# Gamma and beta read from a PSUM bank, one bank for the adapter products, scales by column, and a new order of work

## The edit

Gamma and beta of all languages are loaded once, with a language on each partition. A 0/1 matrix of languages by batches is made on VectorE, and four small products give, for every batch, gamma and beta as columns, which ScalarE copies to SBUF. For each batch TensorE then transposes each of the four 128-long columns, broadcast to 128 columns, into bank 7, so that every partition there has the row; centring and normalising read it there. The adapter's hidden product moves to the bank of its output product, and so waits for the sums of the batch before. The scale of z is computed a column at a time, and its tiles are no longer strided. The first batch's tokens are loaded in halves. All lists of operations, of the engines and of the load queues, are laid out anew.

```diff
-        gam = [sb(f"gam{k}", [P, D]) for k in range(2)]
-        bet = [sb(f"bet{k}", [P, D]) for k in range(2)]
+        affine = sb("affine", [L, 2, D])
+        affineT = sb("affineT", [P, 2 * KD, B])
...
-        amz = [sb(f"amz{k}", [P, 2, 2])[:, :, 0] for k in range(2)]
-        sz = [sb(f"sz{k}", [P, 2, 2])[:, :, 0] for k in range(2)]
+        amz = [sb(f"amz{k}", [P, 2]) for k in range(2)]
+        sz = [sb(f"sz{k}", [P, 2]) for k in range(2)]
...
-        BANK_AD, BANK_DN, BANK_QT, BANK_UP, BANK_IN = 0, 1, 2, 3, 7
+        BANK_AD, BANK_DN, BANK_QT, BANK_UP, BANK_GB = 0, 1, 2, 3, 7
...
+        columns = bank(BANK_GB)[:, 0:2 * KD * B].rearrange("p (c b) -> p c b", b=B)
+        gam = bank(BANK_GB)[:, 0:D]
+        bet = bank(BANK_GB)[:, D:2 * D]
...
-                sp.dma_start(gam[par][:, :], t["gamma"][bass.ds(lang, 1), :].to_broadcast([P, D])) \
-                    .then_inc(s_ldgb[par], 16)
-                sp.dma_start(bet[par][:, :], t["beta"][bass.ds(lang, 1), :].to_broadcast([P, D])) \
-                    .then_inc(s_ldgb[par], 16)
+                sp.dma_start(affine[:, 0, :], t["gamma"]).then_inc(s_ldgb, 16)
+                sp.dma_start(affine[:, 1, :], t["beta"]).then_inc(s_ldgb, 16)
...
+            def load_first_tokens(p):
+                sp.dma_start(tokens(0)[:, 2 * p:2 * p + 2, :], x_tiles[0][:, 2 * p:2 * p + 2, :]).then_inc(s_ldx0[p], 16)
...
+            def choose_languages():
+                dve.wait_ge(s_langs, 16)
+                dve.wait_ge(s_rowof, 1)
+                dve.tensor_scalar(chosen[:, :], langs[:, :], row_of[:, 0:1], None, ALU.is_equal).then_inc(s_chosen, 1)
...
             def centre(b, p):
                 dve.wait_ge(s_nmean[p], b + 1)
-                dve.wait_ge(s_ldgb[b % 2], 32 * (b // 2 + 1))
+                dve.wait_ge(s_gb, b + 1)
                 wait(dve, s_z, pair(b, p - 1))
                 for k in range(2):
                     ins = dve.scalar_tensor_tensor(out=zg[:, k, :], in0=xx[p][:, k, :], scalar=nmean[p][:, k:k + 1],
-                                                   in1=gam[b % 2][:, :], op0=ALU.add, op1=ALU.mult)
+                                                   in1=gam, op0=ALU.add, op1=ALU.mult)
...
-                                                   in1=bet[b % 2][:, :], op0=ALU.mult, op1=ALU.add)
+                                                   in1=bet, op0=ALU.mult, op1=ALU.add)
...
-                dve.tensor_scalar(sz[p], amz[p], QEPS, 1.0 / QMAX, ALU.max, ALU.mult).then_inc(s_sz, 1)
+                for k in range(2):
+                    ins = dve.tensor_scalar(sz[p][:, k:k + 1], amz[p][:, k:k + 1], QEPS, 1.0 / QMAX, ALU.max, ALU.mult)
+                ins.then_inc(s_sz, 1)
...
+            def affine_rows(b):
+                if b == 0:
+                    pe.wait_ge(s_gbT, 1)
+                    pe.wait_ge(s_ldid, 16)
+                wait(pe, s_z, pair(b - 1, 1))
+                for c in range(2 * KD):
+                    ins = pe.transpose(bank(BANK_GB)[:, c * P:(c + 1) * P],
+                                       affineT[:, c, b:b + 1].to_broadcast([P, P]), id32[:, :])
+                ins.then_inc(s_gb, 1)
...
             def adapter_in(b):
                 par = b % 2
                 pe.wait_ge(s_ldT[par], 32 * (b // 2 + 1))
-                wait(pe, s_relu, b)
+                wait(pe, s_xx, pair(b - 1, 1))
...
-                    ins = pe.matmul(bank(BANK_IN)[0:A, :], cw1[par][:, k, :], xT[par][:, k, :],
+                    ins = pe.matmul(bank(BANK_AD)[0:A, :], cw1[par][:, k, :], xT[par][:, k, :],
                                     start=(k == 0), stop=(k == KD - 1))
```

More of the change, by code:

```diff
@@ L164, in build_program @@
         s_ldw2 = sems("s_ldw2", 2)
+        s_ldx0 = sems("s_ldx0", 2)
         s_ldx = sems("s_ldx", 2)
-        s_ldgb = sems("s_ldgb", 2)
+        s_ldgb = sem("s_ldgb")
+        s_langs = sem("s_langs")
+        s_rowof = sem("s_rowof")
+        s_chosen = sem("s_chosen")
+        s_gbc = sem("s_gbc")
+        s_gbT = sem("s_gbT")
+        s_gb = sem("s_gb")
         s_hmm = sem("s_hmm")
@@ L235, in bank_x @@
         def bank_x(b):
-            return BANK_IN if b == 0 else 0
+            return 0
         def bank_y(b):
-            return BANK_AD if b == 0 else 2
+            return BANK_GB if b == 0 else 2
         BANK_U = [3, 4, 7]
@@ L312, in before, with run @@
             return (sem_of[j - n], b + 1) if j >= n else (sem_of[j - n + m], b)
[L314 to L319, removed]
+        def run(first, slot2, ending):
+            first()
+            for s in range(3, B + 1):
                 slot2(s)
+            ending()
         x_tiles = t["x"].rearrange("b (t p) d -> b p t d", p=P)
@@ L405, in slot2 @@
             def slot2(s):
[L406 to L411, removed]
                 on(store2, s - 3, 1)
+                on(transpose2, s - 2, 0)
                 on(store2, s - 3, 2)
-                on(transpose2, s - 2, 0)
+                on(store2, s - 3, 3)
+                on(transpose2, s - 2, 1)
+                on(transpose2, s - 2, 2)
+                on(store2, s - 2, 0)
+                on(load2, s + 3)
+                on(transpose2, s - 2, 3)
             def load_ids():
@@ new lines, in first @@
+            def first():
+                load_first_tokens(0); load_langs(); load_table(); load_affine(); load_first_rows(); load_adapter(0)
+                load_weights(1); load_adapter(1); load_ids(); load_first_tokens(1); load_adapter(2); load_weights(2)
+                load2(0); load2(1); load_weights(3); load_adapter(3); load_taps(); transpose1(0, 0); load_adapter(4)
+                transpose1(0, 1); load_adapter(5); transpose1(0, 2); transpose1(0, 3); transpose1(1, 0)
+                transpose1(1, 1); load_adapter(6); transpose1(1, 2); transpose1(1, 3); transpose1(2, 0)
+                transpose1(2, 1); load_adapter(7); transpose1(2, 2); transpose1(2, 3); transpose1(3, 0)
+                transpose1(3, 1); transpose1(3, 2); transpose1(3, 3); transpose1(4, 0); transpose1(4, 1)
+                transpose1(4, 2); transpose1(4, 3); transpose1(5, 0); transpose1(5, 1); transpose1(5, 2)
+                transpose1(5, 3); transpose1(6, 0); transpose1(6, 1); transpose1(6, 2); load2(2); transpose1(6, 3)
+                transpose1(7, 0); load2(3); transpose1(7, 1); transpose1(7, 2); transpose1(7, 3); transpose2(0, 0)
+                load2(4); transpose2(0, 1); transpose2(0, 2); store2(0, 0); load2(5); transpose2(0, 3)
@@ L451, in _, with ending @@
+            def ending():
+                store2(6, 1); transpose2(7, 0); store2(6, 2); transpose2(7, 1); store2(6, 3); transpose2(7, 2)
+                store2(7, 0); transpose2(7, 3); store2(7, 1); store2(7, 2); store2(7, 3)
+            run(first, slot2, ending)
             sp.wait_ge(p_st[0], 32 * B)
@@ L455, in _, with load_first_weights, load_identity, load_bias_rows @@
         def _(act):
[L456 to L465, removed]
+            def load_first_weights():
+                act.dma_start(raw[0].rearrange("p (k h) -> p k h", k=KD),
+                              t["w1a"].rearrange("(k p) h -> p k h", p=P)).then_inc(s_raw[0], 16)
+            def load_identity():
+                act.dma_start(id32[:, :], t["ident"]).then_inc(s_ldid, 16)
+            def load_bias_rows():
+                act.wait_ge(s_b1z, 1)
+                for i in range(3):
+                    r = 32 * (i + 1)
+                    act.dma_start(b1row[r:r + 3, :], t["b1a"].rearrange("(o p) k -> o (p k)", o=1).to_broadcast([3, H])) \
+                        .then_inc(s_ldb1, 16)
+            def load_bias2():
+                act.dma_start(b2f[:, :], t["b2a"].to_broadcast([P, D])).then_inc(s_ldb2, 16)
             act.wait_ge(s_ones, 1)
@@ L516, in adapter_hidden, with affine_columns @@
                 wait(act, s_admm, pair(b - 1, 1))
-                act.activation(hT[0:A, :], bank(BANK_IN)[0:A, :], ACT.Relu, bias=cb1[b % 2][:, 0:1]) \
+                act.activation(hT[0:A, :], bank(BANK_AD)[0:A, :], ACT.Relu, bias=cb1[b % 2][:, 0:1]) \
                     .then_inc(s_relu, 1)
+            def affine_columns():
+                act.wait_ge(s_gbc, 1)
+                act.activation(affineT[:, :, :], columns, ACT.Copy).then_inc(s_gbT, 1)
             def squares(b, p):
@@ L675, in _ @@
-            run(opening, slot1, closing, slot2)
+                on(last_tap, s - 1, 5)
+                on(last_tap, s - 1, 6)
+                on(last_tap, s - 1, 7)
+                on(round2, s - 2, 0)
+                on(lead_scales, s)
+                on(silu, s - 2, 2)
+                on(lead_q, s)
+                on(lead, s + 1, 0)
+                on(round2, s - 2, 1)
+                on(last_tap, s, 0)
+                on(last_tap, s, 1)
+                on(silu, s - 2, 3)
+                on(lead, s + 1, 1)
@@ new lines, in slot2, with first @@
+                on(evacuate, s + 1, 0)
+                on(last_tap, s, 2)
+                on(round2, s - 2, 2)
```

(121 more changed lines are left out.)

412 lines of the change are left out of this document (130 added, 282 removed).

## The computation

```python
# x [8, 512, 256]; H = 1024; language_ids, subject_id: one number a batch
def cond0(x, ids, W1, b1, W2, b2, gamma, beta):        # adapter and layer norm
    h = relu(einsum('bsh,bha->bsa', x, W1[ids]) + b1[ids][:, None, :])
    x = x + einsum('bsa,bah->bsh', h, W2[ids]) + b2[ids][:, None, :]
    normed = (x - mean(x)) * rsqrt(var(x) + 1e-5)
    return normed * gamma[ids][:, None, :] + beta[ids][:, None, :]
def bitlinear(x, W, b):       # W ternary by its mean, x rounded to 8 bits by its absmax
    xs = clip(max(abs(x), -1), 1e-5); xq = round(x * 127 / xs) * xs / 127
    return xq @ Wq.T + b
def ffn0(x): return bitlinear(gelu(bitlinear(x, W1, b1)), W2, b2)
def cond1(x, ids, weight, bias): return einsum('bnh,boh->bno', x, weight[ids]) + bias[ids]
def ffn1(x): # the same rounding, a depthwise convolution of 3 taps between, then silu
    return bitlin(silu(conv1d(bitlin(x, w1)) + conv_b), w2)
x = x + ffn0(cond0(x, ids0, ...)); x = x + ffn1(cond1(x, ids1, ...))
```

## Where the time went without the edit

| | before |
|---|---|
| time, median of 3 | 319.86 us (319.39 to 322.47) |
| span of the profiled execution | 319.6 us |
| VectorE busy | 276.6 us (87%) |
| PE busy | 264.5 us (83%) |
| GpSimd (POOL) busy | 259.2 us (81%) |
| ScalarE (ACT) busy | 240.6 us (75%) |

### One profiled run, no edit

The page is one execution under the profiler, slowest core; times in us unless marked ns, Lnnn a source line. Parts: engine busy times, 40 slices in busy tenths (PEclk is TensorE's granted clock), DMA queues, the critical chain, the costliest instruction groups (busy, mean ns, idle before and its releaser), DMA issues. The chain is left out here.

```text
span 319.6 us, 6460 instructions
## 1 busy us (share of the span) xinstructions
PE 264.5 (83%) x1676; PEld 179.7 (56%) x1700; DVE 276.6 (87%) x606; ACT 240.6 (75%) x366; POOL 259.2 (81%) x402
## 2 busy tenths in 40 slices
PE   6679878869798887999889797989899898967574
PEld 6234334535455454566656665868587686745452
DVE  0778988896899989955899999999999999999671
ACT  4588897966776487567566888889989888978770
POOL 2567899996898988759999999998989799898310
PEclk9977799999999999999999999999999999999997
DMA  7995773579496368454430333445436373444764
GB/s 249 320 363 118 222 197 76 113 159 213 100 215 126 75 87 178 69 100 91 44 66 2 60 74 66 118 98 91 111 93 122 70 98 82 101 98 100 120 145 115
DMA packets 90745, 39.50 MB, mean 124 GB/s; under 512 B 73005, under 2 KB 88141, under 8 KB 90710
## 3 DMA queue, kind: packets, MB, share of 16 engines
q1 hardware_dynamic: 84532, 30.47, 46.8%
q10 hardware_dynamic: 6178, 8.62, 8.6%
HBM read 18.11 MB, written 4.19 MB: 70 GB/s over the span
## 5 line engine op out<-in xcount | busy, mean ns | idle before, releaser
L812 POOL TENSOR_TENSOR raw_all<-raw_all,mid 128x1024 f32<-128x1024 f32 x32 | 63.7, 2000 | 0.7 <-DVE raw_all L1025 0.7
L548 ACT ACTIVATE g<-banks,dqz 128x1024 f32<-128x1024 f32 x32 | 35.5, 1112 | 24.4 <-POOL r L757 21.2
L805 POOL TENSOR_SCALAR mid<-apad,taps,convb 128x512 f32<-128x512 f32 x64 | 48.8, 774 | 0.5 <-DVE apad L1018 0.5
L608 ACT ACTIVATE banks<-apad,taps 128x512 f32<-128x512 f32 x64 | 42.3, 682 | 6.9 <-DVE apad L1018 6.8
L970 DVE TENSOR_REDUCE am<-g 128x1 f32<-128x1024 f32 x32 | 38.6, 1211 | 8.6 <-ACT g L548 8.5
L1025 DVE SCALAR_TENSOR_TENSOR raw_all<-apad,taps,banks 128x512 f32<-128x512 f32 x64 | 45.8, 743 | 0.0
L1018 DVE TENSOR_TENSOR apad<-banks,dqb 128x512 f32<-128x512 f32 x64 | 40.9, 684 | 4.6 <-PE banks L1337 4.5
L757 POOL TENSOR_SCALAR r<-g,qs 128x1024 uint16<-128x1024 f32 x32 | 36.8, 1153 | 6.2 <-DVE qs L982 5.9
L1365 PE MATMUL banks<-tern,q1T 128*128 128x256 bf16 x256 | 33.8, 276 | 9.5 <-DMA q1T<-r 8.0
L1227 PE MATMUL banks<-tern,qT 128*128 128x512 bf16 x117 | 36.6, 388 | 5.5 <-ACT qcT L540 3.3
L627 ACT ACTIVATE r<-g,qs 128x1024 uint16<-128x1024 f32 x32 | 36.6, 1144 | 5.3 <-DVE qs L1044 3.2
(11 more groups left out here) (116 smaller groups left out, 561.5 us busy)
## 6 DMA issues: line engine op xcount, KB each, us to landing
out_y<-xs SPq DMA_DIRECT2D x32, 128.0 KB, 2.0
xs<-in_x ACTq DMA_DIRECT2D x7, 512.0 KB, 5.7
x2T<-in_xT ACTq DMA_DIRECT2D x4, 512.0 KB, 5.2
wl<-in_cwl SPq DMA_DIRECT2D x8, 256.0 KB, 2.7
xT<-in_xT ACTq DMA_DIRECT2D x3, 512.0 KB, 4.2
raw_all<-in_w1a ACTq DMA_DIRECT2D x1, 1024.0 KB, 5.0
cw<-in_cw SPq DMA_DIRECT2D x16, 64.0 KB, 5.0
gam<-in_gamma SPq DMA_DIRECT2D x8, 128.0 KB, 3.0
```

The costliest lines, as they stand in the source:

```text
L608: act.activation(bank(BANK_U[g % 3]), apad[:, f, 2:S + 2], ACT.Copy, scale=taps[:, f, 2:3]).then_inc(p_last, 1)
L805: pool.tensor_scalar(mid[f // 2 % 2][:, f % 2, :], apad[:, f, 1:S + 1], taps[:, f, 1:2], convb[:, f:f + 1], ALU.mult, ALU.add).then_inc(p_ ...
L812: pool.tensor_tensor(c[:, 2 * q:2 * q + 2, :], c[:, 2 * q:2 * q + 2, :], mid[q % 2][:, :, :], ALU.add).then_inc(p_sum, 1)
```

## Forecast, written ahead of the run

The prediction took VectorE to bound the first block, GpSimd close behind. Of 15 us saved on VectorE perhaps 11 would reach the end: 320 less 11 gives 309 us, range 302 to 317.

## Measured

Change in run time: -3.4%.

The kernel after takes 310.13 us (308.20 to 310.97), the kernel before on the same chip 320.56 us (319.39 to 322.47): a ratio of 0.966 with a 95% interval of 0.961 to 0.971, 10.4 us less. The forecast was 309 us.

The account below looks back on a forecast made before the run.

Parts of the forecast that it names:

- VectorE bounds the first block, and part of its time is standing still: First block, 40 to 140 us: VectorE busy 88.8 of 100 us, GpSimd 86.0; 15 us of VectorE's time could be saved.
- The floor I took, 430 ns: Centring and normalisation in the first block: both would come down to about 430 ns, saving 8.6 and 4.7 us.
- What holds VectorE up: First block: VectorE instructions with two SBUF operands wait for GpSimd's two-tensor operations; those with one in PSUM do not.
- The scale of z: First block: two one-column scales of an estimated 150 ns replace one of 411 ns, saving about 1.8 us of VectorE.
- GpSimd's work stays: First block: GpSimd's 86 us need 91 at 95% busy, so that stretch gives at most 9 us, the block perhaps 11.
- The broadcast loads go, which helps the start a little: Start of the kernel: dropping the broadcast loads of gamma and beta would ease the crowded start a little; no size given.
- The strongest way to no gain: First block: single PSUM buffers tie VectorE and TensorE; waits and seam losses give back 16 us against 15, 321 us.
- The second block keeps its length: Second block: it does the same operations and should keep its length.

## Looking back

### Why the prediction was right

The main cause of the measured gain of 10.4 us (320.56 to 310.13 us, ratio 0.966) is that VectorE's centring and normalisation no longer stand still beside GpSimd's instructions once gamma and beta are read from PSUM. With the same lists, loads and waits, and only gamma and beta read from SBUF instead of PSUM, the kernel takes 329.37 us instead of 316.29: 13.1 us. That gain reaches the end only together with new lists of operations, as said below. The traces of before and after agree: the slowest centring took 2028 ns before and 482 ns after, at medians of 482 and 474.

- **VectorE bounds the first block, and part of its time is standing still.** Right: 14.9 us more of VectorE's busy time made 13.1 us of time in the pair of runs just named. The prediction summed 15 us of it: 8.6 for centring, 4.7 for normalisation, 1.8 for the scale. The rows show 7.3 (21.1 to 13.8 us of busy time), 3.3 (17.2 to 13.9) and 3.3 (6.6 to 3.3), together 13.9. The floor I took, 430 ns, was too low: it is 475 ns with the operand in PSUM, and about 480 with both in SBUF too where nothing holds it up. The scale gave more busy time than I reckoned. The transposes cost TensorE 5.8 us, where I had 4.8.
- **What holds VectorE up.** I named GpSimd's two-tensor operations. That was too narrow: a pair of centrings took 3.29 us behind a GpSimd operation of 1.89 us that reads one tensor. What matters for centring and normalisation is that they take both their tensors from SBUF: 16 of 64 took over 550 ns before the change, each began beside a wide GpSimd operation (on whole rows, over 0.6 us long), and each ended 0.27 or 0.28 us after it; with one tensor in PSUM none took over 483 ns. The Trainium skill, "SBUF — State Buffer", section "Who interferes with whom", states that a VectorE instruction with two SBUF inputs contends with a GpSimd instruction that reads SBUF, and calls the port pair that they share an exclusive lock. The trace agrees for wide operations, 3.29 us against 0.87 for the pair; beside GpSimd's operation on two numbers a partition (790 ns) they took 482 ns at most.
- **The scale of z.** With the one instruction for two numbers put back into the kernel after, it takes 377 ns on average and 2026 at most; two for one number each take 145 ns each and 155 at most. That it was held up was right, though it reads one tensor. That its 1.8 us counted in the sum is not borne out: with it put back alone the kernel took 310.41 us against 310.13, though executions from 306.7 to 313.7 us would not show a cost of 2 us. The Trainium skill, "VectorE: DVE Perf Modes", section "What auto-detection actually checks", gives the condition for a mode that uses both ports for a single source in SBUF: the outermost dimension that is not 1 is even, or equal, in source and destination. Two numbers meet it and were held up, as the rule has it; that a single number stays outside the mode is my reading of the 145 ns, and no other run tests it.
- **"GpSimd's work stays", so that at 95% busy the first block can give 11 us.** This step failed, and another failure hid it. GpSimd's busy time fell from 259.2 to 251.5 us, as the hold-ups go both ways (its scale 270 ns for 333, its inverse deviation 710 for 790); with the operands alone back in SBUF it rose from 251.0 to 258.8 us. From the first sum with the adapter to the first dequantising sum of the second block the kernel became 13.4 us shorter, not 11. That GpSimd's shorter work is what allowed the other 2 us was not tested apart.
- **"The broadcast loads go, which helps the start a little."** Wrong in direction. The first sum with the adapter came at 16.3 us instead of 13.4. TensorE ran at half clock: 0.50 from 12 to 32 us, where the kernel before had 0.88 from 12 to 16 and 0.69 from 16 to 20 us. With six more products ahead of the first real one the clock was 1.00 from 12 to 16 us, and the first sum came at 14.3 us. So 13.4 less 2.8 gave nearly the 11 us forecast, by two errors of opposite sign: that the number is so close is partly luck. Even this sum holds for one trace only, as with 2 us of the start given back the kernel took 310.08 us all the same.
- **The strongest way to no gain.** It was that one bank for gamma and beta and one for the adapter tie the engines together at new seams. Nearly no gain is what came when the lists were left as they were: with the new operations in the lists of before, the kernel took 319.17 us against 322.42, ratio 0.993, with the same 265 us of VectorE busy and 49.8 us of VectorE idle in place of 44.2. But the seams are not shown to be at the banks: VectorE waited 6.6 us for the adapter's products of the first half of the tokens there and 6.7 with the new lists, and what grew was its waiting for the down products (4.6 us for 2.4), the gelu (5.4 for 4.1) and the products ahead of the dequantising sums (4.4 for 2.0). And the new lists with the operands in SBUF took 329.37 us, of which an estimated 6 us are the broadcast loads that were put back with them (316.29 less 310.41). Neither half gave more than 3.3 us; both together gave 10.4 us. The prediction spoke of the order only as a risk, and with the one placing of the transposes that was tried it was a condition.
- **The second block keeps its length.** Right: 167.9 us from its first dequantising sum to the end, now 167.1.

What the shared adapter bank costs by itself was not tried: gamma and beta fill bank 7, so it takes a kernel that reads them from SBUF and shares the adapter's bank. Behind 40 us the kernel after waits for the adapter's products only once, for 1.4 us.

### What to carry to other kernels

When one instruction's mean is far above its median, look at what another engine runs when the long ones begin: here GpSimd held VectorE up for some 14 us in all. Moving one operand to PSUM, at 5.8 us of TensorE, ended 10.6 us of it, and a scale in two instructions of one number each the other 3.3. Time freed on the busiest engine need not reach the end while the fixed lists of all engines are laid out for the old durations: the same operations gave 3 us in the old lists and 10 in new ones. Nor is busy time yet time: 2.5 us of VectorE's busy time, put back in the scale, did not show in the time.

### What was not expected of the hardware

- A VectorE instruction that began beside a wide GpSimd operation and was held up ended at a fixed time after it: 0.27 or 0.28 us for 16 of 16 centrings and normalisations with both tensors in SBUF.
- The hold-up strikes the scale as well, an instruction with one tensor input, when it handles two numbers a partition in strided tiles: 377 ns on average and 2026 at most, against 145 on average and 155 at most for one number. The reciprocal of the same two numbers took 167 ns at most, though 9 of its 16 began beside a wide GpSimd operation.
- A gap of 2.4 us ahead of the first real product was followed, from 12 us on, by 20 us at a granted clock of 0.50. With the gap cut to 0.43 us by more products the clock stayed 1.00 until 16 us, was 0.61 and 0.53 in the two windows between 16 and 24 us, in the first of which TensorE was busy for 0.97 of 4 us, and was 1.00 again from 24 us. The gap alone does not decide it: with the same 2.4 us and the adapter's products first, the clock was 1.00 from 8 to 12 us and 0.91 from 12 to 16, and fell to 0.50 only then.
- In the one execution that was traced, a start 2.0 us earlier was kept until 293 us and lost behind a single transfer that took 4.69 us in place of 3.05. The median time did not change either.
